# Two-bank and one-bank slots for the row maxima of the rotary attention, with GpSimd taking over small work, and an earlier gate path in the first stage

## The edit

In the rotary stage:

- The tiles of row maxima go to slots that are in turn two banks (0 and 1, two tiles, one VectorE instruction of 2 x 512 columns) and one bank (6). TensorE may fill a slot once the slot two before it has been read; before, it was the bank three before.
- VectorE keeps only the negated maximum; GpSimd rounds it into the three parts.
- The second sequence is no longer rotated by VectorE and split by ScalarE and GpSimd. ScalarE copies it raw out of PSUM, and GpSimd rotates and splits it tile by tile between its other work. The butterfly weights, which GpSimd made in this stretch, are spread over it by a table.
- `kT` and `q1T` are made in halves, and `LEAD` goes from 10 to 13.

In the first stage: the loads have semaphores of their own in the order of use, all 16 tiles are normalised with one Newton iteration, softplus is taken of the 8 gate columns first, the gate sums go behind the third `prep` item, their store is one DMA instead of 16, and the broadcast back is in two parts.

```diff
-LEAD = 10
+LEAD = 13
...
+            sp.dma_start(ident, a["cst"][:, 0:P]).then_inc(load_g, 16)
+            sp.dma_start(WLG[0:H * LV, :], a["L0_attn_a_Wdl"]).then_inc(load_g, 16)
+            sp.dma_start(WLG[H * LV:NLG, :], a["L0_attn_a_Wg"]).then_inc(load_g, 16)
+            for w, name in ((Wk, "L0_attn_a_Wk"), (Wq, "L0_attn_a_Wq")):
+                sp.dma_start(w, a[name].rearrange("(h d) m -> d h m", h=H)).then_inc(load_kq, 16)
...
+            sp.dma_start(sums.rearrange("h t p -> (h t) p"), GR).then_inc(gr_stored, 16)
+            sp.wait_ge(gr_stored, 16)
+            sums_everywhere(0, 0)
+            load_distances(0)
...
-            pe.wait_ge(load_x, 32)
-            pe.wait_ge(load_a, 160)
+            pe.wait_ge(load_g, 48)
+            nc.tensor.transpose(bank(4, NLG), WLG[0:NLG, :], ident[0:NLG, 0:NLG]).then_inc(wprod, 1)
+            pe.wait_ge(load_kq, 32)
...
+                    if n == GATE_SUMS_AT:
+                        gate_sums()
+                    if n == GATE_ROWS_AT:
+                        gate_rows()
...
+        def d_items():
+
+            at, last, open_slot = {}, set(), False
+            n = -1
+            for e in (e for e in PLAN if e[0] in ("s1", "os", "bo")):
+                if open_slot and e[0] == "s1" and FIRSTS[e] % 32:
+                    last.discard(previous)
+                    open_slot = False
+                else:
+                    n += 1
+                    open_slot = e[0] == "s1" and n % 2 == 0
+                at[e] = n
+                last.add(e)
+                previous = e
+            return at, last
+
+        D_AT, D_LAST = d_items()
...
-            return bank((0, 1, 6)[n % 3])
+            return bank((0, 6)[n % 2])
...
-            return n - 2
+            return n - 1
...
-                        mm(d_bank(D_AT[e]), Q1T[u % 2][rows, h // 2, P * i:P * i + P],
-                           KT[u % 2][rows, h // 2, BANK * c:BANK * c + BANK],
-                           start=True, stop=True).then_inc(d_full, 1)
+                        one = mm(bank(1) if second_of_slot(e) else d_bank(D_AT[e]), Q1T[u % 2][rows, h // 2, P * i:P * i + P],
+                                 KT[u % 2][rows, h // 2, BANK * c:BANK * c + BANK],
+                                 start=True, stop=True)
+                        if e in D_LAST:
+                            one.then_inc(d_full, 1)
...
+                for T in range(NI, NT):
+                    act.wait_ge(qk_psum, T + 1)
+                    nc.scalar.copy(QK[:, T, :], bank(QK_BANK[T % 4], 2 * D)).then_inc(qk_raw, 1)
...
-                for T in range(NI, NT):
-                    rotate(T)
...
-                        nc.vector.reduce_max(MX[:, u % 2, i, h, c:c + 1], d_bank(n), AX.X).then_inc(d_left, 1)
-                        if i % GROUP == GROUP - 1 and (h, c) == (HG - 1, 1):
+                        at = 64 * (u % 2) + FIRSTS[e] % 64
+                        if e in D_LAST:
+                            dve.wait_ge(d_full, n + 1)
+                            if second_of_slot(e):
+                                nc.vector.reduce_max(MXF[:, at - 1:at + 1], PS[:, 0:2 * BANK].rearrange("p (k s) -> p k s", k=2),
+                                                     AX.X).then_inc(d_left, 1)
+                            else:
+                                nc.vector.reduce_max(MXF[:, at:at + 1], d_bank(n), AX.X).then_inc(d_left, 1)
+                        if (i % GROUP, h, c) == (0, 2, 1) and NC * u + i // GROUP > 0:
+                            negated_maxima(NC * u + i // GROUP - 1)
+                        if e == LAST_S1:
                             dve.wait_ge(d_left, n + 1)
-                            i0 = i + 1 - GROUP
-                            rows = QST[:, NI * b + i0:NI * b + i0 + GROUP, HG * g:HG * g + HG, :]
-                            part = lambda k: rows[:, :, :, MAXROW + k]
-                            nm = NM[:, i0:i0 + GROUP, :]
-                            link(nc.vector.tensor_reduce(nm, MX[:, u % 2, i0:i0 + GROUP], AX.X, ALU.max, negate=True))
-
-                            link(nc.vector.tensor_copy(part(0), nm))
-                            link(tt(nm, nm, part(0), ALU.subtract))
-                            link(nc.vector.tensor_copy(part(1), nm))
-                            link(tt(nm, nm, part(1), ALU.subtract))
-                            nc.vector.tensor_copy(part(2), nm).then_inc(maxrow_ready, 1)
+                            negated_maxima(NU * NC - 1)
...
+                    ptt(ROT1, qk, cos, ALU.mult)
+                    ptt(ROT2[:, :, :, 0:hd], qk[:, :, :, hd:DH], sin[:, :, :, 0:hd], ALU.mult)
+                    link(ptt(ROT2[:, :, :, hd:DH], qk[:, :, :, 0:hd], sin[:, :, :, hd:DH], ALU.mult))
+                    link(ptt(qk, ROT1, ROT2, ALU.add))
+                    stacks = [t[:, T, :, 0:MAXROW].rearrange("p h (n d) -> p h n d", d=DH) for t in (QST, KST)]
+
+                    at = [[slice(0, 3), slice(3, 6, 2), slice(4, 5)], [slice(2, 5), slice(1, 6, 4), slice(0, 1)]]
+                    for k in range(3):
+                        for q in range(2):
+                            piece = stacks[q][:, :, at[q][k], :]
+                            src = (qk if k == 0 else RES)[:, q]
+                            last = nc.gpsimd.tensor_copy(piece, src.unsqueeze(2).broadcast_to([P, HB, 3 - k, DH]))
+                        if k < 2:
+                            link(last)
...
+                    pool.wait_ge(nm_ready, n + 1)
+                    rows = QST[:, NI * b + i0:NI * b + i0 + GROUP, HG * g:HG * g + HG, :]
+                    part = lambda k: rows[:, :, :, MAXROW + k]
+                    nm = NM[:, i0:i0 + GROUP, :]
+                    link(nc.gpsimd.tensor_copy(part(0), nm))
+                    link(ptt(nm, nm, part(0), ALU.subtract))
+                    link(nc.gpsimd.tensor_copy(part(1), nm))
+                    link(ptt(nm, nm, part(1), ALU.subtract))
+                    nc.gpsimd.tensor_copy(part(2), nm).then_inc(maxrow_ready, 1)
+
+                both_factors = butterfly_weights()
+                for T in range(NI, NI + 2):
+                    rotate_and_split(T)
+                max_rows(0)
+                done = 0
+                for n in range(1, NU * NC):
+                    if n + NI + 1 < NT:
+                        rotate_and_split(n + NI + 1)
+                    for _ in range(POOL_FACTORS.get(n, 0)):
+                        both_factors(done)
+                        done += 1
+                    max_rows(n)
```

More of the change, by code:

```diff
@@ L49 @@
 SLOT = 64
[L51 to L52 removed]
+QPART = (0, 0, 0, 1, 2, 1)
+KPART = (2, 1, 0, 0, 0, 1)
 MAXROW = DH * len(QPART)
 NC = 2
[L56 removed]
+LEAD = 13
+Q2T_AT = 14
 EPS_LIN = 1e-6
@@ L98, in build @@
         load_x = sem("load_x")
+        load_g = sem("load_g_then_s")
+        load_kq = sem("load_kq_then_b")
+        load_ov = sem("load_ov_then_l")
+        load_c = sem("load_c_then_bf_out")
         load_a = sem("load_a")
@@ L154, in build @@
         gr_stored = sem("gr_stored")
-        gb_ready = sem("gb_ready")
+        gb_ready = [sem(f"gb_ready{k}") for k in range(len(GB_CHUNKS))]
         prep_psum = sem("prep_psum")
@@ L180, in build, with prep_on_act @@
         NPREP = len(prep_items(0))
+        LG_BANK = [4, 5, 0, 1]
+        GATE_SUMS_AT, GATE_ROWS_AT = 3, 4
+        def prep_on_act(n):
+            return n < NPREP or n % 2 == 0
         def prep_wait(eng, count):
-            eng.wait_ge(prep_ev[0], (count + 1) // 2)
-            if count >= 2:
-                eng.wait_ge(prep_ev[1], count // 2)
+            on_act = sum(prep_on_act(n) for n in range(count))
+            eng.wait_ge(prep_ev[0], on_act)
+            if count > on_act:
+                eng.wait_ge(prep_ev[1], count - on_act)
         def prep_dest(b, kind, k):
@@ L367, in first @@
                     done[0] += 1
-            plan.extend([("kT", 0), ("q1T", 0)])
+            plan.extend([("kT", 0, 0), ("kT", 0, 1), ("q1T", 0, 0), ("q1T", 0, 1)])
             first(per // 2)
-            plan.append(("kT", 1))
+            plan.append(("kT", 1, 0))
+            first(per // 2 + 4)
+            plan.append(("kT", 1, 1))
             first(per // 2 + 8)
-            plan.append(("q1T", 1))
-            first(per + 4)
+            plan.append(("q1T", 1, 0))
+            first(per // 2 + 12)
+            plan.append(("q1T", 1, 1))
+            first(per + 9)
             plan.append(("q2T", 0, 0))
@@ L412, in d_bank, with second_of_slot @@
         def d_bank(n):
-            return bank((0, 1, 6)[n % 3])
+            return bank((0, 6)[n % 2])
+        def second_of_slot(e):
+            return any(f not in D_LAST and D_AT[f] == D_AT[e] for f in PLAN if f[0] == "s1" and f != e)
         def d_left_before(n):
-            return n - 2
+            return n - 1
         PV_BANK = 7
@@ L554, in _, with sums_everywhere, store_distances @@
             sp.wait_ge(skew_zero, 32)
[L556 to L566, removed]
```

(116 more changed lines are left out.)

258 lines of the change are left out of this document (130 added, 128 removed).

## The computation

```python
# first layer (decay attention), 8 heads
g = -jax.nn.softplus(x @ Wg.T + bg)
lam = jax.nn.softplus(dl + Lparam[None, None])
G = jnp.cumsum(g, axis=1)
scores = jnp.einsum('bthd,bshd->bhts', q, k) * scale
A = scores * decay * lamw            # decay = exp(G_t - G_s), masked
y = jnp.einsum('bhts,bshd->bthd', A, v)
...
# third layer (rotary attention), 16 heads of 8
q = _apply_rotary(freqs, q)
kv = _apply_rotary(freqs, kv)
att = jnp.einsum('bmd,bnd->bmn', q * SCALE, kv)
attn = jax.nn.softmax(att, axis=-1)
out = jnp.einsum('bij,bjd->bid', attn, kv)
return out @ Wout + bout
```

## Where the time went without the edit

| | |
|---|---|
| median of 3 runs | 1334.13 us (1331.69 to 1338.06) |
| the profiled execution's own time | 1336.11 us, span 1334.3 us |
| mean granted TensorE clock | 0.899 |
| busy: TensorE, VectorE | 1062.4 us (80%), 1055.3 us (79%) |
| busy: ScalarE, GpSimd | 634.3 us (48%), 484.9 us (36%) |
| rotary stage, row maxima (`L1819`) | 512 instructions, 320.9 us busy, from 635.2 to 1038.8 us |

### One profiled run, no edit

The page is one execution under the profiler, slowest core; times in us unless marked ns, Lnnn a source line. Parts: engine busy times, 40 slices in busy tenths (PEclk is TensorE's granted clock), DMA queues, the critical chain, the costliest instruction groups (busy, mean ns, idle before and its releaser), DMA issues. The chain is left out here.

```text
span 1334.3 us, 20076 instructions
## 1 busy us (share of the span) xinstructions
PE 1062.4 (80%) x6139; PEld 611.3 (46%) x6139; DVE 1055.3 (79%) x2743; ACT 634.3 (48%) x1008; POOL 484.9 (36%) x671
## 2 busy tenths in 40 slices
PE   3677989997889995655898879898889865787767
PEld 3346778755667784433222222232222243564545
DVE  5538998827999859988898889889889589885770
ACT  1234545423444542112777667777677721332322
POOL 1114544304554425661715272131300166332140
PEclk9688999997999998866589889999999988798979
DMA  5163321233322101000000110010000000000001
GB/s 162 56 198 126 97 94 63 85 104 126 117 73 64 64 1 59 1 0 0 32 17 16 33 48 17 32 48 1 16 2 1 1 22 1 0 1 1 1 1 32
DMA packets 51256, 60.54 MB, mean 45 GB/s; under 512 B 2106, under 2 KB 45922, under 8 KB 51172
## 3 DMA queue, kind: packets, MB, share of 16 engines
q1 hardware_dynamic: 51172, 59.51, 14.1%
HBM read 40.56 MB, written 18.94 MB: 45 GB/s over the span
## 5 line engine op out<-in xcount | busy, mean ns | idle before, releaser
L1819 DVE TENSOR_REDUCE BIG<-PS 128x1 f32<-128x512 f32 x512 | 320.9, 684 | 40.6 <-PE PS L924 39.5
L1351 ACT ACTIVATE MID<-PS 128x1024 f32<-128x1024 f32 x193 | 189.9, 1025 | 47.1 <-PE PS L934 47.1
L924 PE MATMUL PS<-MID 64*128 64x512 bf16 x512 | 171.6, 412 | 38.1 <-DVE BIG L1819 26.2
L2061 POOL TENSOR_TENSOR MID<-MID 128x256 f32<-128x256 f32 (+1 forms) x128 | 101.1, 792 | 266.7 <-ACT MID L1230 251.2
L709 PE MATMUL PS<-BIG,XNT 128*128 (+4 forms) x384 | 154.8, 516 | 2.8 <-DVE BIG L1689 2.8
L738 PEld LDWEIGHTS PS<-BIG,MID 128*128 128x128 f32 x1152 | 142.8, 197 | 14.0 <-issue 7.8
L738 PE MATMUL PS<-BIG,MID 128*128 (+1 forms) x1152 | 144.7, 281 | 0.2 <-ACT MID L1244 0.2
L934 PE MATMUL PS<-MID 64*128 64x512 bf16 x512 | 128.7, 397 | 17.8 <-ACT MID L1345 13.3
L924 PEld LDWEIGHTS PS<-MID 64*128 64x128 bf16 x512 | 40.2, 95 | 220.9 <-DVE BIG L1819 193.9
L1227 ACT ACTIVATE MID<-BIG,GT 128x128 f32 (+13 forms) x112 | 81.1, 724 | 117.0 <-DVE MID L1629 116.3
L728 PE MATMUL PS<-CST,MID 128*128 128x128 f32 x576 | 91.0, 286 | 39.9 <-DVE MID L1661 38.8
(11 more groups left out here) (294 smaller groups left out, 1971.6 us busy)
## 6 DMA issues: line engine op xcount, KB each, us to landing
skew<-MID SPq DMA_DIRECT2D x16, 1024.0 KB, 4.7
MID<-skew SPq DMA_DIRECT2D x16, 1024.0 KB, 5.6
BIG<-sums SPq DMA_DIRECT2D x2, 4096.0 KB, 16.0
MT<-in_L_ffn_up_weights SPq DMA_DIRECT2D x5, 512.0 KB, 3.8
NW<-in_L_ffn_down_weights SPq DMA_DIRECT2D x5, 512.0 KB, 3.7
NW<-in_L_ffn_up_weights SPq DMA_DIRECT2D x4, 512.0 KB, 3.6
MT<-in_L_ffn_down_weights SPq DMA_DIRECT2D x4, 512.0 KB, 3.7
skew<-CST SPq DMA_DIRECT2D x2, 512.0 KB, 5.4
```

What stands on the lines that cost most here:

```text
L924: mm(d_bank(D_AT[e]), Q1T[u % 2][rows, h // 2, P * i:P * i + P], KT[u % 2][rows, h // 2, BANK * c:BANK * c + BANK], start=True, stop=True) ...
L1351: nc.scalar.activation(PSLOT[n % NP], slot, ACT.Exp).then_inc(a_left, 1)
L1819: nc.vector.reduce_max(MX[:, u % 2, i, h, c:c + 1], d_bank(n), AX.X).then_inc(d_left, 1)
L2061: ptt(E[:, k, c:c + w], E[:, k, c:c + w], WN[:, T % 2, bass.ds(h, 1), 256 - w:256].rearrange("p o s -> p (o s)"), ALU.mult).then_inc(ew_re ...
```

## Timing with the edit

The edit cost 0.81% of the run time.

The changed kernel takes 1346.38 us (median of 7 runs, 1341.01 to 1348.89) against 1334.13 us before: the ratio is 1.0081, with a 95% interval of 1.0056 to 1.0105. It is slower. The profiled execution has a span of 1341.2 us beside 1334.3 us, a mean granted clock of 0.904, and TensorE and VectorE busy for 1041.4 and 997.1 us: both do less and the kernel lasts longer.

The account below looks back on a forecast made before the run. The prediction took the first stage as a chain, all on the path, and VectorE's row maxima as setting the rotary stage's pace; 1334 - 22 - 11 - 16 - 12 + 35 = 1308 us, range 1274 to 1338.

Parts of the forecast that it names:

- The first stage: First stage: projections no longer wait for the gate sums and start some 22 us earlier, all on the path: -22 us.
- Rotating the second sequence on GpSimd instead of VectorE: Start of the rotary stage: VectorE no longer rotates the second sequence before the first maximum: -11 us.
- Rounding the maxima on GpSimd: Rotary stage: VectorE is spared rounding the maxima, which held it from 840.71 to 841.94 us, 16 times: about -16 us.
- the other side: Strongest way to end slower: stall in full, and GpSimd, behind its rotations and butterfly weights, delivers rounded maxima late: about 1345 us.
- The fixed cost of pairing two tiles in one instruction: Rotary stage, row maxima on VectorE: pairing some 170 tiles saves about 0.07 us of fixed cost each: -12 us.
- The stalls of the shallower slots: Rotary stage: VectorE waits while TensorE refills pairs, +68 us, about half replacing the 40.6 us idle of before: +35 us.

## Review

### Why the prediction was wrong

The prediction was 1308 us, between 1274 and 1338 us, and faster by over 0.5% with a chance of 0.77; the kernel took 1346.38 us against 1334.13 us before. Times of stretches below are those of the profiled executions, and "by the ratios" compares two kernels by their ratios to the kernel before, timed beside each.

**The main cause.** The kernel is slower because the matmuls that fill a two-bank slot are broken apart in TensorE's order of work: value products and second logits stand between them, while VectorE has only the 0.6 us of a single bank to bridge. With the second matmul of each pair moved up behind the first and nothing else changed, the kernel took 1285.67 us, 61 us less by the ratios. With three single banks instead of the slots it took 1312.75 us, and the slots alone, put into the kernel before, made that 64 us slower (1402.57 against 1338.31 us). In the changed kernel, 66.1 of the 104.9 us that VectorE idles ahead of its 172 pairs stand ahead of the 44 that have a value product inside.

**The first stage, forecast at -22 us by projections that no longer wait for the gates.** Right, and its mechanism too, but the total is near partly by luck, as two things that it did not count nearly cancel. The attention starts 29.0 us sooner (55.10 for 84.10 us). In the kernel before TensorE had finished the logits of the gates at 32.20 us, stood idle for 13.15 us and came to the projections at 53.13 us; that order was worth some 21 us. The rest, some 8 us, is a gain that the forecast did not count: with the loads in the order of use TensorE begins at 8.44 instead of 17.30 us. On the way to the first rotation of the rotary stage 4.8 us are lost again and 24.2 us remain; in between, the same 2464 matmuls keep TensorE busy for 438.4 instead of 433.7 us, at a mean granted clock of 0.89 instead of 0.91.

**Rotating the second sequence on GpSimd instead of VectorE, -11 us.** Right in kind, too large: the time from the first rotation to the first maximum went from 33.3 to 29.0 us. The rotations had hidden something. Before, the first transposes of the stage ran beside them (TensorE at `L911` from 623.73 us, ScalarE's copies to 629.3 us); now these stand open between the end of the splitting at 601.68 us and the first maximum at 606.84 us, 5.2 us. The splitting itself took 12.9 instead of 10.7 us with GpSimd at work beside it.

**Rounding the maxima on GpSimd, -16 us.** This came out near its size by two errors. The move is worth 21 us with the slots (with the rounding put back on VectorE the kernel took 1367.30 us) and 11 us with single banks (1325.21 against 1312.75 us). What VectorE was spared was more than forecast from one instance of 1.23 us: in the kernel before, the six operations of the rounding add up to 32.9 us, 2.06 us each time, because some of the small ones are slow, and only the reduction to the negated maxima stays on VectorE, at about 3.5 us. The list of one of the small adds in the kernel before (durations are least, median, most, in ns):

```profile
L1829 DVE TENSOR_TENSOR BIG<-BIG x16: 184/189/1286, 657.7 to 1040.0; 128x16 f32<-128x16 f32 x16
```

Against it stands a cost that the sum left out and only the sentence on the other side named, for a wrong reason: TensorE waits for the rounded maxima (24.7 us in the changed kernel, 32.4 us with single banks). GpSimd was not busy with rotations or weights; it was itself waiting for VectorE each time. VectorE takes the negated maxima only behind the seventh tile of the next half (at 850.80 us, 3.8 us after the last maximum of its half), GpSimd then needs until 852.68 us, and with the lead of 13 tiles the transposes that use the result stand behind the ninth tile. With single banks, a lead of 17 instead of 13 cut the wait to 1.8 us and the time by 37 us, to 1276.10 us.

**The fixed cost of pairing two tiles in one instruction, -12 us.** The size per instruction holds. Undelayed, the start behind a pair comes after 607.98 - 606.84 = 1.14 us and the one behind a single tile after 0.60 us, 1.74 us for three tiles against 1.81 us (9.66 us for 16 tiles before). But ahead of 98 of the 172 pairs VectorE waits for TensorE, and there a shorter instruction gains nothing.

**The stalls of the shallower slots, +35 us.** This is the step that failed. The stall of the broken pairs had been worked out at 68 us, 1.0 us for the 43 pairs with a value product inside and 0.3 us for 85 with second logits. (The order of work has 44 of the one and 72 of the other kind, which by the same prices is 66 us.) Then half was struck off, as if it took the place of the 40.6 us that VectorE idled before. It did not: the idle time rose from 40.6 to 116.8 us in the changed kernel, by 76 us, and from 40.6 to 110.9 us, by 70 us, where the slots alone were put in. The new idle time came on top of the old. The prices were rather low: in the changed kernel VectorE idles 1.5 us ahead of a pair with a value product inside, and 1.2 us with the rounding back on VectorE, where nothing waits for GpSimd.

For the stretch from the first to the last row maximum the terms of rounding, pairing and stalls (-16, -12 and +35 us) made +7 us, and +36.0 us were measured; with the 68 us left whole they would have made +40 us. That this lies near is not proof of each term. Without the slots the rest of the change lengthened the stretch by 3.0 us (403.6 to 406.6 us), where -16 us had been forecast for it: VectorE was spared some 29 us there, but idled 36 us longer (76.7 for 40.6 us), beside the 32.4 us in which TensorE waited for the rounded maxima and which the sum did not hold. The slots then added 33.0 us, where -12 and +35 had made +23 us. Put into the kernel before, the slots added 65.6 us. So they cost less in the changed kernel. Part of their stall there seems to take the place of the wait for the rounding (24.7 us with the slots, 32.4 us without), and not of the old idle time.

**The other side.** The outcome named as the strongest against the forecast, stall in full and rounded maxima late, had been put at 1345 us, and this is what came (1346.38 us), with another reason for the lateness. It stood outside the range, which ended at 1338 us, and the chance of 0.13 for slower gave too little weight to a stall that had been worked out from rows.

### What to carry to other kernels

When a buffer is made of fewer and larger slots, read the order of the engine that fills it: all that stands between the first and the last write of a slot adds to its refill, and the reader can bridge only what it still holds in the other slot. Keep the writes of a slot together, with the long instructions behind them (61 us here). When small work goes to another engine, count its latency from the moment at which the input is complete, and not only that engine's load: give the input away at once, and move the first user of the result by as much (a lead of four more tiles was worth 37 us with single banks). And a stall worked out from rows stays whole, unless the trace shows which idle time it replaces.

### What the runs showed of the hardware

**Small VectorE operations beside GpSimd.** An add of 128x16 that takes 0.19 us took up to 1.29 us on VectorE. The timeline of the kernel before shows a cast and an add of the rounding that each end within 0.06 us of one of GpSimd's long operations:

```profile
728.79 3.02 POOL L2118 TENSOR_TENSOR SP<-BIG,MT 128x512 f32<-128x512 f32 x2
...
730.77 1.10 DVE L1828 CAST BIG<-BIG 128x16 bf16<-128x16 f32 x1
731.89 1.26 POOL L2120 TENSOR_TENSOR BIG<-SP 128x512 f32<-128x512 f32 x1
731.91 1.29 DVE L1829 TENSOR_TENSOR BIG<-BIG 128x16 f32<-128x16 f32 x1
```

At 682.49 us, with GpSimd idle, the same add took 0.19 us. The Trainium skill, "GPSIMD Engine Reference", section "1. Specifications", says that GpSimd shares its SBUF interfaces with VectorE and that they contend when a VectorE instruction has two SBUF inputs (or runs in a 2-port mode). The trace agrees for the add, which has two; the cast has one such input, and it was slow as well, at 1.10 us. The same roundings on GpSimd took 0.23 to 0.26 us each, nearly all of them.

**The clock at the start of the stage.** Each row below gives the stretch, its length, busy time and count of PE, PEld, DVE, ACT and POOL, granted clock, DMA share and GB/s. The first is from the changed kernel, where TensorE had been busy for only 3.36 of 10 us from 590 to 600 us; the second is from the kernel before, so the low clock is not new with the change.

```profile
607.00:655.00 48.00, 33.36 (x130) 8.66 (x129) 35.82 (x42) 14.32 (x15) 10.04 (x27) 0.51 0.00 0
```

```profile
635.00:655.00 20.00, 18.92 (x63) 5.74 (x60) 17.24 (x29) 19.64 (x17) 14.62 (x8) 0.50 0.00 1
```

At 0.51 of full speed, the 1.2 GHz level, one of the matmuls of the first logits takes 0.61 us (661.11 us in the kernel before) instead of 0.39 us. The timeline of the changed kernel in that stretch, where nothing stands between the firsts:

```profile
608.77 1.23 DVE L1917 TENSOR_REDUCE BIG<-PS 128x2 f32<-128x1024 f32 x1
...
609.91 0.68 DVE L1920 TENSOR_REDUCE BIG<-PS 128x1 f32<-128x512 f32 x1
...
610.05 1.20 PE L996 MATMUL PS<-MID 64*128 64x512 bf16 x3 [0.73 <-DVE BIG L1917]
...
610.71 1.23 DVE L1917 TENSOR_REDUCE BIG<-PS 128x2 f32<-128x1024 f32 x1
```

Three tiles take 610.71 - 608.77 = 1.94 us, more than the 1.81 us with three single banks, which keep their pace at the low clock. So here even unbroken pairs lose their gain where the granted clock is half: VectorE waits for the refill of the pair, which the single maximum does not cover. It is not the main loss: the first 64 tiles took 51.4 us (606.84 to 658.19) against 48.0 us before (635.24 to 683.26), 3.3 of the 36.0 us.
